# Sixteen-head attention on Trainium2: scores and exponents contract over 128 rows of zero-padded keys in place of 32

## What was changed

The keys get one zero-padded copy per head: `kz[:, g, j, :]` is zero except for the 32 rows of head j. Scores and exponents then take all 128 rows of `qg` or `qx` against `kz`, one full matmul per head, in place of one on a group of 32 rows. The stripes of `kz` are written by three routes: for group 0, VectorE writes heads 0 and 1 and ScalarE heads 2 and 3; for group 1, ScalarE writes all four; for groups 2 and 3, ScalarE writes `kg` as before and four DMAs each move the stripes. GpSimd zeroes `kz` beforehand. The group matmuls share the three rotating PSUM banks of the exponents, and the last group moves from slot 6 to slot 8. The identity matmul runs in every second of the first 14 slots.

```diff
-    GROUP_SLOT = (None, 2, 4, 6)
+    GROUP_SLOT = (None, 2, 4, 8)
...
-    qg, kg = (sb(n, [P, NGROUP, S], F32R) for n in ("qg", "kg"))
+    qg, kg = sb("qg", [P, NGROUP, S], F32R), sb("kg", [P, 2, S], F32R)
+    kz = sb("kz", [P, NGROUP, GH, S], F32R)
...
             m.issue_loads(sp)
+            for g, moved in ((2, s.keys_moved_2), (3, s.keys_moved_3)):
+                sp.wait_ge(s.act_served, group_item(g, 1) + 1)
+                sp.wait_ge(s.zeroed, g + 1)
+                for j in range(GH):
+                    sp.dma_start(kz[rows(j, QUAD), g, j, :].bitcast(F32), kg[rows(j, QUAD), g - 2, :].bitcast(F32)).then_inc(moved, 16)
...
             def scores(p):
...
                 for i in range(2):
-                    pe.matmul(ps[:, SC + 2 * (k % 2) + i, :], qg[rows(j + i, QUAD), g, tile(qt)],
-                              kg[rows(j + i, QUAD), g, :], start=True, stop=True,
-                              tile_position=(QUAD * (j + i), 0)).then_inc(s.scored, 1)
+                    pe.matmul(ps[:, SC + 2 * (k % 2) + i, :], qg[:, g, tile(qt)], kz[:, g, j + i, :], start=True,
+                              stop=True).then_inc(s.scored, 1)
...
             def exponent(e):
...
                 for i in range(2):
-                    last = pe.matmul(ps[:, EX + k % 3, half(i)], kg[rows(j, QUAD), g, tile(2 * pair + i)],
-                                     qx[rows(j, QUAD), v, :], start=True, stop=True, tile_position=(QUAD * j, 0))
+                    last = pe.matmul(ps[:, EX + k % 3, half(i)], kz[:, g, j, tile(2 * pair + i)],
+                                     qx[:, v, :], start=True, stop=True)
                 last.then_inc(s.e_ready, 1)
...
-                if n < LAG:
+                if n < LAG and n % 2 == 0:
                     keep_warm(m, pe, OUT, 1, HALF)
...
             def copy_group_k(g):
+                bank = EX + group_item(g, 1) % 3
                 act.wait_ge(s.k_grouped, g + 1)
-                act.activation(kg[:, g, :], ps[:, STACK + 1, :], ACT.Identity,
-                               bias=m.ones_rows[:, 0:1]).then_inc(s.groups_done, 1)
+                if g >= 2:
+                    act.activation(kg[:, g - 2, :], ps[:, bank, :], ACT.Identity,
+                                   bias=m.ones_rows[:, 0:1]).then_inc(s.act_served, 1)
+                    return
+                act.wait_ge(s.zeroed, g + 1)
+                for j in range(2 - 2 * g, GH):
+                    own = rows(j, QUAD)
+                    last = act.activation(kz[own, g, j, :], ps[own, bank, :], ACT.Identity, bias=m.ones_rows[own, 0:1])
+                last.then_inc(s.act_served, 1)
...
+            pool.memset(kz[:, 0, :, :].bitcast(F32), 0.0).then_inc(s.zeroed, 1)
             pool.wait_ge(s.half_set, 1)
             norm.invert(m, pool)
+            pool.wait_ge(s.xn_done, NT)
+            for g in range(1, NGROUP):
+                pool.memset(kz[:, g, :, :].bitcast(F32), 0.0).then_inc(s.zeroed, 1)
+                if g == 1:
+                    pool.memset(m_pad[:], 0.0).then_inc(s.set_pool, 1)
...
+            dve.wait_ge(s.k_grouped, 1)
+            dve.wait_ge(s.zeroed, 1)
+            for j in range(2):
+                own = rows(j, QUAD)
+                dve.tensor_scalar(kz[own, 0, j, :], ps[own, EX + group_item(0, 1) % 3, :], m.ones_rows[own, 0:1], None,
+                                  ALU.add).then_inc(s.keys_spread, 1)
```

More of the change, by code:

```diff
@@ L224, in finish_item, with group_item @@
         return g + min(turn_slot(g) // 2, STEPS // 2)
+    def group_item(g, w):
+        return 2 * g + w
     def exp_item(e):
-        return e + sum(max_slot(v) <= LAG + e for v in range(UNITS))
+        return 2 * NGROUP + e + sum(max_slot(v) <= LAG + e for v in range(UNITS))
     def max_item(v):
-        return v + max(max_slot(v) - LAG, 0)
+        return 2 * NGROUP + v + max(max_slot(v) - LAG, 0)
     s = Store()
     (s.xn_done, s.x_turned, s.xn_copied, s.q_ready, s.k_ready, s.v_ready, s.q_high, s.k_high, s.v_copied, s.scaled,
-     s.selectors, s.k_split, s.q_split, s.q_grouped, s.k_grouped, s.groups_done, s.scored, s.dve_served, s.m_split,
+     s.selectors, s.k_split, s.q_split, s.q_grouped, s.k_grouped, s.keys_spread, s.keys_moved_2, s.keys_moved_3, s.zeroed, s.scored, s.dve_served, s.m_split,
      s.m_turned, s.e_ready, s.act_served, s.av_done, s.o_copied, s.o_turned, s.a_turned, s.a_copied,
@@ L238, in attention_block @@
         "xn_done x_turned xn_copied q_ready k_ready v_ready q_high k_high v_copied scaled selectors k_split q_split "
-        "q_grouped k_grouped groups_done scored dve_served m_split m_turned e_ready act_served av_done "
+        "q_grouped k_grouped keys_spread keys_moved_2 keys_moved_3 zeroed scored dve_served m_split m_turned e_ready act_served av_done "
         "o_copied o_turned a_turned a_copied y_ready y_done normal x_done set_pool bias_ready "
@@ L279, in group_q @@
                     pe.wait_ge(s.q_split, 1)
-                else:
-                    pe.wait_ge(s.groups_done, 2 * g - 1)
-                group(g, 0, ps[:, STACK, :], slice(0, S)).then_inc(s.q_grouped, 1)
+                k = group_item(g, 0)
+                if k >= 3:
+                    pe.wait_ge(s.act_served, k - 2)
+                group(g, 0, ps[:, EX + k % 3, :], slice(0, S)).then_inc(s.q_grouped, 1)
             def group_k(g):
@@ L286, in group_k @@
                     pe.wait_ge(s.k_split, 1)
-                else:
-                    pe.wait_ge(s.groups_done, 2 * g)
-                group(g, 1, ps[:, STACK + 1, :], slice(0, S)).then_inc(s.k_grouped, 1)
+                k = group_item(g, 1)
+                if k >= 3:
+                    pe.wait_ge(s.act_served, k - 2)
+                group(g, 1, ps[:, EX + k % 3, :], slice(0, S)).then_inc(s.k_grouped, 1)
             def scores(p):
@@ L294, in scores @@
                 k = pair_item(p)
-                if u == 0:
-                    pe.wait_ge(s.groups_done, 2 * (g + 1))
+                if p == 0:
+                    pe.wait_ge(s.act_served, group_item(g, 0) + 1)
+                    pe.wait_ge(s.keys_spread, 2)
+                elif g < 2 and u == (g == 0):
+                    pe.wait_ge(s.act_served, group_item(g, 1) + 1)
+                elif u == 0:
+                    pe.wait_ge(s.act_served, group_item(g, 0) + 1)
+                    pe.wait_ge(s.keys_moved_2 if g == 2 else s.keys_moved_3, 16 * GH)
                 if k >= 2:
@@ L324, in exponent @@
                     pe.wait_ge(s.act_served, max_item(v) + 1)
-                if k >= 3:
-                    pe.wait_ge(s.act_served, k - 2)
+                pe.wait_ge(s.act_served, k - 2)
                 for i in range(2):
-                    last = pe.matmul(ps[:, EX + k % 3, half(i)], kg[rows(j, QUAD), g, tile(2 * pair + i)],
-                                     qx[rows(j, QUAD), v, :], start=True, stop=True, tile_position=(QUAD * j, 0))
+                    last = pe.matmul(ps[:, EX + k % 3, half(i)], kz[:, g, j, tile(2 * pair + i)],
+                                     qx[:, v, :], start=True, stop=True)
                 last.then_inc(s.e_ready, 1)
@@ L429, in copy_group_q @@
                 act.wait_ge(s.q_grouped, g + 1)
-                act.activation(qg[:, g, :], ps[:, STACK, :], ACT.Copy).then_inc(s.groups_done, 1)
+                act.activation(qg[:, g, :], ps[:, EX + group_item(g, 0) % 3, :], ACT.Copy).then_inc(s.act_served, 1)
             def copy_group_k(g):
+                bank = EX + group_item(g, 1) % 3
                 act.wait_ge(s.k_grouped, g + 1)
-                act.activation(kg[:, g, :], ps[:, STACK + 1, :], ACT.Identity,
-                               bias=m.ones_rows[:, 0:1]).then_inc(s.groups_done, 1)
+                if g >= 2:
[7 more added lines that the diff above has]
+                last.then_inc(s.act_served, 1)
             def exponential(e):
@@ L501, in _ @@
             pool.memset(va[:, :, :, HD0:HD0 + 1], 1.0).then_inc(s.set_pool, 1)
-            pool.memset(m_pad[:], 0.0).then_inc(s.set_pool, 1)
+            pool.memset(kz[:, 0, :, :].bitcast(F32), 0.0).then_inc(s.zeroed, 1)
             pool.wait_ge(s.half_set, 1)
             norm.invert(m, pool)
+            pool.wait_ge(s.xn_done, NT)
[3 more added lines that the diff above has]
+                    pool.memset(m_pad[:], 0.0).then_inc(s.set_pool, 1)
             pool.wait_ge(s.set_pool, 3)
@@ L559, in _ @@
                                      op0=ALU.add, op1=ALU.subtract).then_inc(s.k_split, 1)
+            dve.wait_ge(m.loaded, 16 * m.loads)
+            dve.wait_ge(s.k_grouped, 1)
[4 more added lines that the diff above has]
+                                  ALU.add).then_inc(s.keys_spread, 1)
             dve.wait_ge(s.bias_ready, 1)
-            dve.wait_ge(m.loaded, 16 * m.loads)
             dve.tensor_tensor(bo_row[:], m.bo_row[:], ps[:, SC + 3, 0:P], ALU.add).then_inc(s.y_done, 1)
@@ L570, in _ @@
             for at in range(6 * L1):
-                rows = HCH[at % 3][1]
```

(5 more changed lines are left out.)

## The computation

```python
xn = layernorm(x)                                  # 512 x 128
q, k, v = xn @ Wq.T + bq, xn @ Wk.T + bk, xn @ Wv.T + bv
q, k, v = heads(q), heads(k), heads(v)             # 16 heads, 512 x 8 each
attn = softmax(q @ k.T * 8 ** -0.5)                # 16 x 512 x 512
x = x + layernorm(merge(attn @ v) @ Wo.T + bo)
```

## The kernel as it stood

| | us |
|---|---|
| median of 3 runs | 374.52 (371.58 to 378.44) |
| the profiled execution | 371.58 |
| span of its slowest core (core 3) | 369.8 |
| spans of the other cores | 354.1 to 367.4 |
| busy on core 3: TensorE / VectorE / ScalarE / GpSimd | 328.4 / 207.6 / 148.6 / 97.5 |
| mean granted TensorE clock, core 3 (all cores: 0.722 to 0.822) | 0.722 |

### Its profile

One profiled execution on the slowest core, in us unless ns is written; L12 is line 12 of the kernel. 1 busy time (PEld: TensorE's weight loads), 2 busy tenths in 40 slices (PEclk: granted clock), 3 DMA queues, 4 the chain that ended last, 5 costly groups with the idle time before them and its releaser, 6 DMA issues. The chain is left out here.

```text
span 369.8 us, 7395 instructions; the slowest of 8 cores (354.1 to 369.8 us)
## 1 busy us (share of the span) xinstructions
PE 328.4 (89%) x2928; PEld 238.3 (64%) x2928; DVE 207.6 (56%) x574; ACT 148.6 (40%) x289; POOL 97.5 (26%) x165
## 2 busy tenths in 40 slices
PE   5999999999997996998899969899799999774992
PEld 5564454444475745888575558795688999653952
DVE  2485545451005699654566994545668997323623
ACT  3444555454513265786135567844125400101020
POOL 5011103233001456700955476000113220000201
PEclk9995555555556888888888888888777788655686
DMA  5880000000000462000000400000000000000000
GB/s 115 249 242 19 2 1 2 0 1 3 0 2 0 147 215 66 2 3 1 2 0 0 101 0 2 2 3 0 0 4 0 4 2 0 5 4 2 2 0 28
DMA packets 10627, 11.35 MB, mean 31 GB/s; under 512 B 4704, under 2 KB 7648, under 8 KB 10592
## 3 DMA queue, kind: packets, MB, share of 16 engines
q1 hardware_dynamic: 10448, 10.61, 10.4%
q10 hardware_dynamic: 144, 0.26, 0.2%
HBM read 8.77 MB, written 0.26 MB: 24 GB/s over the span
## 5 line engine op out<-in xcount | busy, mean ns | idle before, releaser
L190 PE MATMUL ps<-ident 128*128 128x128 f32 x386 | 60.8, 324 | 8.9 <-DMA ident<-in_ident 4.0
L190 PEld LDWEIGHTS ps<-ident 128*128 128x128 f32 x386 | 57.0, 235 | 11.8 <-issue 7.7
L536 DVE TENSOR_REDUCE a_negm<-ps 128x2 f32<-128x1024 f32 x32 | 38.6, 1222 | 28.5 <-PE ps L300 28.5
L328 PE MATMUL ps<-a_qx,a_kg 32*128 32x256 f32 x128 | 36.4, 478 | 2.3 <-ACT a_prob L442 2.3
L442 ACT ACTIVATE a_prob<-ps 128x512 f32<-128x512 f32 x64 | 33.7, 599 | 8.0 <-PE ps L328 8.0
L339 PE MATMUL ps<-a_prob,a_va 128*32 128x256 f32 x256 | 33.9, 634 | 0.0
L328 PEld LDWEIGHTS ps<-a_qx,a_kg 32*128 32x128 f32 x128 | 23.2, 295 | 16.1 <-issue 8.3
L921 ACT ACTIVATE b_prob<-ps,b_low_scaled,b_root 128x128 f32<-128x128 f32 x64 | 23.2, 475 | 1.8 <-DVE b_low_scaled L1047 1.8
L300 PE MATMUL ps<-a_kg,a_qg 32*128 32x512 f32 x64 | 23.5, 686 | 0.0
L988 POOL TENSOR_TENSOR b_rot<-b_rot,b_swap 128x1024 f32<-128x1024 f32 x8 | 18.9, 2356 | 12.4 <-DVE b_swap L1033 12.4
L300 PEld LDWEIGHTS ps<-a_kg,a_qg 32*128 32x128 f32 x64 | 9.1, 253 | 14.9 <-issue 11.2
(11 more groups left out here) (351 smaller groups left out, 669.2 us busy)
## 6 DMA issues: line engine op xcount, KB each, us to landing
b_past<-b_v SPq DMA_DIRECT2D x14, 128.0 KB, 3.7
b_wqkv<-in_b_wqkv SPq DMA_DIRECT2D x2, 768.0 KB, 7.0
c_w_taps<-in_c_taps SPq DMA_DIRECT2D x1, 768.0 KB, 4.6
b_w<-in_b_w SPq DMA_DIRECT2D x2, 341.0 KB, 7.9
b_wo<-in_b_wo SPq DMA_DIRECT2D x2, 256.0 KB, 7.7
b_direct<-in_b_direct SPq DMA_DIRECT2D x2, 256.0 KB, 4.5
b_swap<-in_b_swap SPq DMA_DIRECT2D x2, 256.0 KB, 4.6
c_w_cos<-in_c_cos SPq DMA_DIRECT2D x1, 512.0 KB, 5.7
```

The lines of the kernel that those rows point to most:

```text
L190: pe.matmul(m.ps[:, bank, at:at + P], m.ident[:], m.ident[:], start=True, stop=True)
L328: last = pe.matmul(ps[:, EX + k % 3, half(i)], kg[rows(j, QUAD), g, tile(2 * pair + i)], qx[rows(j, QUAD), v, :], start=True, stop=True, t ...
L536: dve.tensor_reduce(negm[:, g, qt, j:j + 2], ps[:, bank:bank + 2, :], AX.X, ALU.max, negate=True).then_inc(s.dve_served, 1)
```

## Forecast, written ahead of the run

TensorE, nearly always busy at clock 0.50, was taken to bound the attention loop. Savings of 10, 4, 8 and 3 us less 2 us for copying make 23; 3 taken back gives 354.5 us, between 341 and 373.

## Measured

New time over old: 0.956, so faster.

| | before | after |
|---|---|---|
| median of 13 runs, us | 375.45 (366.98 to 379.2) | 353.71 (349.5 to 368.68) |
| the profiled execution, us | 371.58 | 358.71 |
| span of its slowest core | 369.8 (core 3) | 356.9 (core 1) |
| spans of all cores | 354.1 to 369.8 | 338.3 to 356.9 |
| mean granted clock, slowest core (all cores) | 0.722 (0.722 to 0.822) | 0.801 (0.801 to 0.917) |

The ratio is 0.956, with a 95% interval of 0.949 to 0.963: faster. It stands for 14 to 19 us.

A forecast was written before the change was run, and what follows sets the result against it.

The forecast's parts named there:

- Filling all rows keeps the clock high: Attention loop: matmuls filling all 128 rows keep TensorE's clock high, where 32-row matmuls ran at 0.50.
- The round of two slots: Attention loop: two slots with scores go from 1.74 to 1.3 to 1.4 us; 25 steps save 10 us.
- the rest of the loop: Maxima, turned outputs and boundaries of the eight halves: about 20 of the loop's 80 us, shrinking by 8 us.
- The folds behind the loop: Folds after the attention loop, also at the low clock before: they give 3 us.
- Copying and zeroing ahead of the first scores: Before the first scores: several more operations in that chain cost 2 us.
- 3 us taken back for throttling: Allowance for partial throttling, like the 0.81 clock of a later stage: 3 us less gain.
- The way to the other side: Loop clock falls anyway, perhaps on one core, and lost overlap is paid: about 386 us; chance of slower 0.13.

## Review

### Why the prediction was right, and which of its terms were off

**The main cause.** The change makes the program faster because TensorE runs the attention loop at 2.4 GHz in place of 1.2 GHz: the granted clock between 60 and 75 us is 1.00 after and 0.50 before, with TensorE busy for 98% of the stretch in both. The loop, from the first exponents to the last turned output, takes 62.1 in place of 81.1 us. With scores and exponents put back on 32 rows and all else of the change kept, the clock is 0.50 again on all cores, the loop takes 80.7 us, and the program is 2.0% slower than the kernel before. It entered the loop at 0.50, but seven cores of the kernel before entered it at 1.00 and fell to 0.50 within 1.8 to 4.0 us of their first exponents, so the entry does not explain it. The copies by three routes, the rotating banks and the padding bring nothing by themselves. Narrow matmuls also ran beside each other and wide ones behind each other; no run tells which of the two, the rows or the array to itself, counts for the clock.

**Filling all rows keeps the clock high: right.** The forecast took this from two stretches of the trace before, 0.50 in the loop of 32-row matmuls and 0.81 in a later stage on 128 rows. It did not say which matmuls matter. With the scores alone wide the clock was 1.00 in the loop while scores ran and fell 4 to 7 us behind them, with narrow exponents and value matmuls left (ratio 0.969). With the exponents alone wide it was 0.50 until 87 us or later on five of eight cores and until 60 to 78 us on the others (379.28 beside 377.84 us for the kernel before). Entered at 1.00, behind a start with wide scores, the same mix stayed at 1.00 (ratio 0.946). With everything wide behind a start with narrow scores, all cores entered at 0.50 and rose within 1.9 to 4.5 us.

**The time: 354.5 us was forecast, 353.7 us measured.** The forecast was 20 us less than the kernel before; the ratio of 0.956 (0.949 to 0.963) says 14 to 19 us, so it was slightly too large a gain, and that the two times agree within 1 us is in part luck. On the slowest cores of the two profiled executions 12.9 us were saved, where the terms came to 23 us before 3 us were taken back. A round below is what TensorE does in two slots, and the loop consists of eight halves of 256 queries each. The terms fared differently:

- *The round of two slots, 1.74 us to 1.3 to 1.4 us, 25 times, worth 10 us: mis-sized.* The round with scores, two exponents and a value block went from 1.74 to 1.70 us. The forecast added 0.85 us for the 1024 columns of the lost overlap and halved the whole for the clock. Halving gives 0.43 us for the scores and as much for the exponents; by the timeline scores, exponents and values take 0.57 us each, one behind the other. The saving came from lighter rounds, which before the change cost as much: one with scores, a single exponent and a value block went from 1.74 to 1.46 us, and one without the scores from 1.74 to 1.00 us. The forecast also put the rest of the loop at 20 us, but 32 rounds of 1.74 us leave 25 of the 81.1 us; and it took an exponential as 0.54 us where its row has 599 ns, on which nothing hung, as two of them stay below the round. Behind the first two, the halves went from 9.6 to 11.3 us down to 7.4 to 8.6 us, maxima and turned outputs included. For the loop as a whole the forecast was 22 us and 19.0 us was measured, so the sum held better than its first term.
- *The folds behind the loop, 3 us: smaller.* 1.7 us, as the clock falls again there: it was 0.50 on core 1 from 98 to 104 us.
- *Copying and zeroing ahead of the first scores, 2 us: right for that chain, but it missed the clock.* The first scores began 1.8 us later on core 3 (16.6 us; before the change they begin at 14.8 us, and not near 18 us). The clock fell to 0.50 on four of eight cores of the profiled execution, which began their exponents at 32 to 34 us, the others at 26 to 27. The slowest core was one of the four: it began them 8.0 us later than the slowest core before, 6 us more than the forecast had and most of the 10 us between 23 and 12.9. What starts the dip is open. TensorE stood idle for 0.9 us ahead of the first scores on six cores, waiting for the spread keys; of these, four kept the clock and two fell. On the other two the clock had fallen by 14.7 us, ahead of the first scores. Before the change, without that wait, one core dipped as well, from 15.5 us, and began its exponents at 35.0 us. With the identity matmuls back in all 14 slots the clock still dipped on five cores, but was back from 21 us on four of them; the ratio was the same, 0.957.
- *3 us taken back for throttling: none was measured.* The loop ran at 1.00 on all cores, and the rest of the program took 251.9 us, before the change 252.1 us. The 0.81 is a cost of that rest in both kernels: the two cores of each execution that stood at 1.00 from 150 to 165 us took 238 to 241 us for it, the other six 247 to 255 us.

**The way to the other side: right in kind, priced somewhat low.** The forecast had 386 us if the clock stayed low and the lost overlap was paid in full, with 0.85 us lost in a round. With wide exponents and narrow scores at 0.50 a round took 2.89 in place of 1.74 us, 1.15 us lost though only one of the two parts was wide. With both wide at 0.50, wide scores and wide exponents took 0.85 us each ahead of the first value matmuls; with the value block of 1.01 us that makes a round of 2.7 us, an estimate, as no core ran the full round at that clock. The kernel with narrow scores gained nothing, although its last two halves ran at 1.00.

**The pages.** The Trainium skill, in "TensorE: Matmul & The Clock Gate", Part 3, describes that matmuls with small contractions run concurrently when each sits in a row group of its own. The trace agrees on the concurrency: before the change two scores of 512 columns and four exponent matmuls of 256 shared 0.80 us. Here that form lost to one without any concurrency, because its clock stayed at half.

### What to carry to other kernels

When a stretch in which TensorE is always busy shows a granted clock of 0.50, count the rows that its matmuls fill before anything else: zero-padding the contraction to 128 rows gave up the overlap of row groups and still shortened this loop by 23%. Price the padded form at both clock levels, for at the low one it is the dearer form. Look also at the clock with which a loop is entered: here the shortest loop had a wide start and then narrow scores beside wide exponents, 59.9 us on all cores against 62.1 to 62.2 us for everything wide. Whether the whole program is faster so is not shown: the ratios, 0.946 (0.931 to 0.960) and 0.956 (0.949 to 0.963), overlap, and on the same chip the kernel with narrow scores at the start and everything wide behind it came to 348.23 us at best, against 347.48 us.

### What the runs showed of the hardware that was not expected

- The same mix of matmuls ran at 0.50 or at 1.00, depending on the level at which it was entered: wide exponents with narrow scores gave rounds of 2.89 us in one run and 1.66 us in the other. At 0.50 it was the less stable: three of eight cores rose between 60 and 78 us, and none fell in the other run.
- Matmuls on rows that are mostly zero kept the clock up: three quarters of the rows of each padded key are zero, and the clock was 1.00 with them and 0.50 when the same kernel left them out.
- Value matmuls on 128 rows, four at a time in 32 columns each, did not keep the clock up beside narrow exponents, once the wide scores had ended: it was 0.50 from 80 to 90 us.
- What a block costs beyond its columns depends on its neighbours. At 0.50, wide scores and wide exponents in turn, 1024 columns each, started 0.85 us apart, which is one column for each period of 1.2 GHz. At 1.00 the same two started 0.47 to 0.49 us apart ahead of the first value matmuls, and 0.57 us apart with value matmuls in the round. The cause is open.
